# Turning the last batch's attention with VectorE and transfers, and its energies one step earlier

## What was changed

Batch 3's attention is not transposed on TensorE any more. Its softmax rows are written to `last_attn`, which lies where the turned rows of the FFN come later. VectorE turns them in 32x32 blocks (`turn_attn`), 16 transfers place the blocks in `last_attnT` (`place_attn`), and the mix of batch 3 reads them there. Both buffers share their room with the f16 halves of the FFN's input. In `place_attn` and in `place_rows` each partition now moves one run of 2 KB, where `place_rows` moved four runs of 512 bytes; so the rows within a contraction come in another order, and q of batch 3, x of batch 3 and the gate and up weights are laid in that order too. Batch 3's projections come right after batch 2's energies, and its energies ahead of batch 1's last two mix tiles; then come batch 2's transposes and the eight mix tiles of batches 2 and 3. The PSUM banks of batch 2's transposes and of the mix of batches 2 and 3 change. The order of the work on VectorE and ScalarE is written anew to fit, with the rounding of some weights moved into the FFN of batch 0 and within it. (Lines that only repeat the loops of before for batches 0 and 1 are cut.)

```diff
-        hT_all = ctxT[:, 0:LT, :].rearrange("p k (i n) -> p k i n", n=P)
+        hT_all = ctxT[:, 0:LT, :].rearrange("p i (k n) -> p i k n", n=P)
...
-        hT_hi = sb("hT_hi", [P, 2 * KT, L], F16)
-        hT_lo = sb("hT_lo", [P, 2 * KT, L], F16)
+        last_attn = ctxT[:, LT:2 * LT, :]
+        hT = sb("hT", [P, 2, KT * L], F32)
+        halves = [hT[:, i, :].bitcast(F16).rearrange("p (m k l) -> p m k l", m=2, k=KT) for i in range(2)]
+        hT_hi, hT_lo = [[h[:, m, :, :] for h in halves] for m in range(2)]
+        turned_attn = hT[:, 0, :].rearrange("p (j t c) -> p j t c", t=LT, c=32)
+        last_attnT = hT[:, 1, :].rearrange("p (i k n) -> p i k n", i=4, k=NT)
...
-        t_bank = bank[4:6] + bank[0:2]
-        e_bank = t_bank
-        mix_bank = [[bank[2], bank[3], bank[2], bank[3]]] * (NB - 1) + [[bank[2], bank[3], bank[6], bank[7]]]
+        e_bank = bank[4:6] + bank[0:2]
+        t_bank = [e_bank, e_bank, [bank[6], bank[7], bank[2], bank[6]]]
+        mix_bank = [[bank[2], bank[3], bank[2], bank[3]]] * 2 + [[bank[7], bank[3], bank[2], bank[6]]] * 2
...
             def place_rows(b):
                 sp.wait_ge(rows_turned, b * LT + LT)
-                columns = turned.rearrange("p (k g) t c -> p k g (t c)", g=4)
                 for i in range(4):
                     for g in range(4):
-                        sp.dma_start(hT_all[32 * g:32 * (g + 1), :, i, :], columns[32 * i:32 * (i + 1), :, g, :]
+                        sp.dma_start(hT_all[32 * g:32 * (g + 1), i, :, :].rearrange("p k n -> p (k n)"),
+                                     turned[32 * i:32 * (i + 1), 4 * g:4 * (g + 1), :, :].rearrange("p k t c -> p (k t c)")
                                      ).then_inc(hT_landed[b], 16)
+            def place_attn():
+                sp.wait_ge(attn_turned, NT)
+                for i in range(4):
+                    for g in range(4):
+                        sp.dma_start(last_attnT[32 * g:32 * (g + 1), i, :, :].rearrange("p k n -> p (k n)"),
+                                     turned_attn[32 * i:32 * (i + 1), 4 * g:4 * (g + 1), :, :].rearrange("p k t c -> p (k t c)")
+                                     ).then_inc(last_landed, 16)
...
             load_weights(9)
             load_column(4)
             load_weights(10)
+            load_weights(11)
+            load_column(5)
+            place_attn()
             load_xT(3)
-            load_column(5)
-            for t in range(11, 14):
-                load_weights(t)
+            load_weights(12)
             place_rows(0)
-            for t in range(14, 3 * NJ):
+            for t in range(13, 3 * NJ):
                 load_weights(t)
...
+            def turn_attn():
+                for n in range(NT):
+                    dve.wait_ge(attn_done, (NB - 1) * NT + n + 1)
+                    nc.vector.transpose(turned_attn[:, :, n, :], last_attn[:, n, :].rearrange("p (j c) -> p j c", c=32)
+                                        ).then_inc(attn_turned, 1)
             def turn_rows(b):
+                if b == 0:
+                    dve.wait_ge(attn_turned, NT)
                 for l in range(LT):
                     dve.wait_ge(norm_done, b * LT + l + 1)
...
+            magic_numbers(5)
+            round_weights(3)
+            x1_rows(1, 0)
+            for n in range(NT):
+                energy_max(2, n)
+            magic_numbers(6)
+            for l in range(3):
+                h_parts(0, l)
+            for n in range(NT):
+                invert_sum(2, n)
+            round_weights(4)
+            magic_numbers(7)
+            x1_rows(1, 1)
             last = NB - 1
-            x1_rows(last - 1, 3)
+            for n in range(NT):
+                energy_max(last, n)
+            h_parts(0, 3)
+            h_statistics(0)
+            for n in range(NT):
+                invert_sum(last, n)
+            x1_rows(1, 2)
+            turn_attn()
+            x1_rows(1, 3)
+            round_weights(6)
+            x_parts(2)
+            x_statistics(2)
+            x1_rows(2, 0)
+            turn_rows(0)
+            x1_rows(2, 1)
+            x_parts(last)
+            x_statistics(last)
+            x1_rows(2, 2)
+            magic_numbers(8)
+            round_weights(7)
+            x1_rows(2, 3)
             bound_products()
-            magic_numbers(11)
+            magic_numbers(9)
             x1_rows(last, 0)
             round_weights(9)
-            scale_products()
-            magic_numbers(12)
-            round_weights(10)
-            x1_rows(last, 1)
-            magic_numbers(13)
             for k in range(KT):
                 copy_hT_lo(0, k)
+            scale_products()
+            x1_rows(last, 1)
+            magic_numbers(10)
+            magic_numbers(11)
...
             def weights_beside(n):
                 if n == 0:
+                    round_weights(10)
+                elif n == 1:
                     round_weights(11)
+                    magic_numbers(12)
+                elif n == 3:
+                    magic_numbers(13)
+                    add_magic(12)
+                elif n == 4:
+                    subtract_magic(12)
+                    add_magic(13)
                     magic_numbers(14)
-                elif n == 1:
-                    add_magic(12)
-                elif n == 2:
-                    subtract_magic(12)
+                elif n == 5:
+                    subtract_magic(13)
+                    add_magic(14)
                     magic_numbers(15)
-                elif n == 3:
-                    round_weights(13)
-                elif n == 4:
+                elif n == 6:
+                    subtract_magic(14)
+                elif n == 7:
                     magic_numbers(16)
-                    round_weights(14)
-                elif n == 5:
                     magic_numbers(17)
-                    round_weights(15)
-                elif n == 7:
+                    add_magic(15)
+                elif n == 8:
+                    subtract_magic(15)
                     round_weights(16)
-                elif n == 8:
+                elif n == 9:
                     round_weights(17)
...
-                        if n in (1, 2):
-                            h_parts(b + 1, 2 * (n - 1))
-                            h_parts(b + 1, 2 * (n - 1) + 1)
+                        if n == 2:
+                            for l in range(LT):
+                                h_parts(b + 1, l)
                         if n == 3:
                             h_statistics(b + 1)
                         if n == 6:
                             turn_rows(b + 1)
-                        if n in (9, 10):
-                            copy_hT_lo(b + 1, 2 * (n - 9))
-                            copy_hT_lo(b + 1, 2 * (n - 9) + 1)
+                        if n == 10:
+                            for k in range(KT):
+                                copy_hT_lo(b + 1, k)
...
             def copy_qk(b, i):
                 act.wait_ge(qk_filled, b * 2 + (i + 1))
-                nc.scalar.activation([qT, kT][i][:, b % 2, :], c_bank[i][:], ACT.Identity, bias=bias[:, i:i + 1]
+                dst, src = [qT, kT][i][:, b % 2, :], c_bank[i][:]
+                if b == NB - 1 and i == 0:
+                    dst, src = by_rows(dst), src.rearrange("p (i t c) -> p i t c", i=4, t=LT)
+                nc.scalar.activation(dst, src, ACT.Identity, bias=bias[:, i:i + 1]
                                      ).then_inc(qk_done, 1)
             def exponentials(b, n):
                 act.wait_ge(max_done, b * NT + (n + 1))
-                nc.scalar.activation(attn[:, n, :], e_bank[n][:], ACT.Exp,
+                nc.scalar.activation((last_attn if b == NB - 1 else attn)[:, n, :], e_bank[n][:], ACT.Exp,
                                      bias=col(neg_max, b * NT + n), accum_out=col(exp_sum, b * NT + n)
                                      ).then_inc(exp_done, 1)
             def normalise(b, n):
                 act.wait_ge(inv_done, b * NT + (n + 1))
-                nc.scalar.activation(attn[:, n, :], attn[:, n, :], ACT.Copy, scale=col(inv_sum, b * NT + n)
+                rows = (last_attn if b == NB - 1 else attn)[:, n, :]
+                nc.scalar.activation(rows, rows, ACT.Copy, scale=col(inv_sum, b * NT + n)
                                      ).then_inc(attn_done, 1)
...
+                copy_attnT(1, k)
+            shift_weights(4)
+            shift_weights(5)
+            square_column(2)
+            for n in range(NT):
+                exponentials(2, n)
+            copy_qk(3, 0)
+            copy_qk(3, 1)
+            for n in range(NT):
+                normalise(2, n)
+            shift_weights(6)
+            square_column(3)
+            for n in range(NT):
+                exponentials(3, n)
+            for n in range(NT):
+                normalise(3, n)
+            for k in range(NT):
+                copy_attnT(2, k)
+            for l in range(LT):
```

(175 more changed lines are left out.)

## The program it belongs to

```python
def attention(x_normed, ctx):                 # x (4, 512, 512), ctx (4, 512, 256)
    query = einsum('bnc,dc->bnd', ctx, Wq) + bq          # d = 128
    key = einsum('bnc,dc->bnd', ctx, Wk) + bk
    a = softmax(einsum('bnd,bmd->bnm', query, key), axis=-1)
    return einsum('bln,bmn->blm', x_normed, a)

def ffn(h):                                   # weights rounded to float8_e4m3
    gate = silu((h @ q(gate_w)) * gate_scale)            # 512 -> 1536
    up = (h @ q(up_w)) * up_scale
    return ((gate * up) @ q(down_w)) * down_scale        # 1536 -> 512

x = x + attention(layernorm(x), ctx)
x = x + ffn(layernorm(x))
```

## Where the time went without the edit

| what | before |
|---|---|
| median of 3 runs | 350.38 us |
| the profiled execution's own time | 350.09 us |
| its span on the core | 348.3 us |
| TensorE (PE) busy | 342.3 us (98%) |
| VectorE (DVE) busy | 214.2 us (62%) |
| ScalarE (ACT) busy | 179.4 us (52%) |
| GpSimd (POOL) busy | 133.9 us (38%) |
| TensorE's share of the chain that ended last | 94% |
| granted TensorE clock, mean | 0.996 |

### Its profile

How to read it: one execution, slowest core, us unless ns; L and a number is a source line. 1 busy time by engine, 2 the same in 40 slices (tenths; PEclk the granted TensorE clock), 3 DMA queues, 4 the chain that set the end, 5 groups by cost and what they waited for, 6 DMA issues and landing times.

```text
span 348.3 us, 4334 instructions
## 1 busy us (share of the span) xinstructions
PE 342.3 (98%) x1425; PEld 159.4 (46%) x1425; DVE 214.2 (62%) x341; ACT 179.4 (52%) x270; POOL 133.9 (38%) x95
## 2 busy tenths in 40 slices
PE   8999999999999999999999999999999999999994
PEld 6454545445444444444444444444444444444441
DVE  0699897897968887646556546654653453233235
ACT  2578785696646763434477365455733323322230
POOL 1076643641000100206069825715983039970003
PEclk9999999999999999999999999999999999999998
DMA  7999795923601002200000220000013002510003
GB/s 260 426 417 410 298 398 198 358 72 75 224 11 54 0 0 67 54 0 0 2 1 0 55 68 0 1 0 0 0 44 76 2 0 90 196 75 0 0 2 120
DMA packets 17869, 35.30 MB, mean 101 GB/s; under 512 B 2112, under 2 KB 10560, under 8 KB 16064
## 3 DMA queue, kind: packets, MB, share of 16 engines
q1 hardware_dynamic: 17568, 34.76, 27.9%
q10 hardware_dynamic: 288, 0.39, 0.3%
HBM read 26.75 MB, written 4.19 MB: 89 GB/s over the span
## 4 chain that ended last, share of the span: by engine, by line
PE 94%; DVE 5%; issue 0%; DVEq 0%
PE bank L950 24%; PE bank L951 24%; PE bank L906 13%; PE bank L960 12%; PE bank L959 12%; PE bank L873 4%; PE bank L883 4%; PE bank L892 2%; PE bank L913 1%; DVE attnT L672 1%; DVE ctxT L481 1%; DVE part L402 1%; DVE x_all L474 1%; DVE attnT L677 1%; DVE magic L431 0%; DVE up_q L446 0%
## 5 line engine op out<-in xcount | busy, mean ns | idle before, releaser
L596 DVE SCALAR_TENSOR_TENSOR attn<-bank,scales,attn 128x512 f32<-128x512 f32 x48 | 36.0, 750 | 79.3 <-PE bank L951 76.8
L950 PE MATMUL bank<-hT_hi,gate_q 128*128 128x512 f16 x192 | 72.8, 379 | 0.0
L951 PE MATMUL bank<-hT_lo,gate_q 128*128 128x512 f16 x192 | 72.8, 379 | 0.0
L950 PE MATMUL bank<-hT_hi,up_q 128*128 128x512 f16 x192 | 72.8, 379 | 0.0
L951 PE MATMUL bank<-hT_lo,up_q 128*128 128x512 f16 x192 | 72.8, 379 | 0.0
L816 ACT ACTIVATE f_hi<-attn 128x512 f16<-128x512 f32 x47 | 29.6, 630 | 83.0 <-DVE attn L596 83.0
L959 PE MATMUL bank<-down_q,f_hi 128*128 (+1 forms) x188 | 71.3, 379 | 0.0
L960 PE MATMUL bank<-down_q,f_lo 128*128 (+1 forms) x188 | 71.3, 379 | 0.0
L601 DVE TENSOR_TENSOR f_lo<-attn,f_hi 128x512 f16<-128x512 f32 x47 | 44.9, 955 | 30.6 <-ACT f_hi L816 30.6
L906 PE MATMUL bank<-attnT,xT 128*128 128x512 f32 x128 | 56.5, 593 | 0.1
L813 ACT ACTIVATE attn<-bank,scales 128x512 f32<-128x512 f32 x48 | 32.7, 680 | 45.5 <-PE bank L951 45.5
(11 more groups left out here) (88 smaller groups left out, 382.8 us busy)
## 6 DMA issues: line engine op xcount, KB each, us to landing
raw<-in_w_all SPq DMA_DIRECT2D x18, 512.0 KB, 8.3
column<-in_w_cols SPq DMA_DIRECT2D x6, 1024.0 KB, 10.2
x_all<-in_x_rows SPq DMA_DIRECT2D x4, 1024.0 KB, 12.1
xT<-in_x_cols SPq DMA_DIRECT2D x4, 1024.0 KB, 8.1
ctxT<-ctxT SPq DMA_DIRECT2D x64, 64.0 KB, 2.0
out_x<-x_all SPq DMA_DIRECT2D x12, 256.0 KB, 2.0
ctxT<-in_ctx_cols SPq DMA_DIRECT2D x7, 256.0 KB, 6.0
out_x<-attnT SPq DMA_DIRECT2D x4, 256.0 KB, 2.0
```

The lines of the kernel that those rows point to most:

```text
L596: nc.vector.scalar_tensor_tensor(fused[:, q, :], gu_bank[q][1][:], col(scales, j * 2 + (IT + q)), silu[:, q, :], ALU.mult, ALU.mult).then_ ...
L950: mm(dst[:], lhsT, hT_hi[:, (b % 2) * KT + k, :], start=(k == 0), stop=False)
L951: t = mm(dst[:], lhsT, hT_lo[:, (b % 2) * KT + k, :], start=False, stop=(k == KT - 1))
```

## A guess before measuring

TensorE was taken to bound the kernel where the change acts, with VectorE and the queue off the path if they keep up. The sum: 350.38 - 1.75 - 0.5 + 0.5 = about 348.6 us, range 348.0 to 349.9.

## Measured

New time over old: 1.002, so close to no change.

The changed kernel takes 351.35 us (median of 13 runs, 350.79 to 352.21) against 350.40 us (349.97 to 351.50) for the kernel before, run beside it: a ratio of 1.002, interval 1.001 to 1.0029. It is slower by 0.2 to 0.3% (0.95 us between the medians), where 348.6 us was forecast. The profiled execution took 351.0 us, with a span of 349.2 us (348.3 before).

The account below looks back on a forecast made before the run.

Parts of the forecast that it names:

- 16 transposes off TensorE, 1.75 us saved: Attention part on TensorE: batch 3's 16 transposes leave it, minus 1.75 us; VectorE transposes and transfers replace them off the path.
- the sum's other two terms, 0.5 us each way: Beside the 1.75 us: minus 0.5 us for most of the energies wait closed, plus 0.5 us for small new waits.
- Energies one step earlier close a 0.57 us wait: Attention part: energies ahead of the mix should close most of the 0.57 us wait after batch 3's energies.
- Batch 2's transposes and first mix tile wait 0.3 us for ScalarE's copies: TensorE, batch 2: transposes and first mix tile wait for ScalarE's copies of the same banks, an estimated 0.3 us.
- A fuller VectorE costs up to 0.3 us in the feed-forward of batch 0: Batch 0's feed-forward: the more crowded VectorE adds a small new wait, up to 0.3 us.
- the low halves of batch 0 at 90 us: VectorE: they move ahead of batch 3's second row, end near 90 us and don't hold the feed-forward.
- The strongest way to slower: Batch 3's mix: late normalising on ScalarE delays attention and x; 4 us wait less 2 saved, about 352.4 us; slower: 0.07.
- turned at 63 us as counted: Batch 3's attention: turned and ready near 63 us, landed near 67, ahead of its mix at 78.8 us.
- x was expected near 73 us: Transfer queue: batch 3's x, 8.1 us behind the turned attention, lands near 73 us, ahead of 78.8 us.

## Review

### Why the prediction was wrong

The main cause: in the new order of work one of the three float8 weight pieces that GpSimd rounds (piece 8) comes late, and VectorE's queue stands behind it. VectorE prepares the piece at 78.6 us instead of 60.6, and GpSimd has it behind batch 3's layer-norm factors, whose statistics come at 78 us. So it was rounded from 80.55 to 90.36 us, where before it was finished at 75.3 us, and everything that VectorE had queued behind piece 9, which must wait for piece 8, came late. TensorE, 1.7 us ahead by then, lost 1.98 and 0.51 us at the start of the feed-forward. With piece 8 begun early on both engines and all else as in the changed kernel, the time fell from 1.002 to 0.9973 of the kernel before, by 1.65 us, and both gaps were gone from the trace. With only VectorE's preparation early nothing was won (351.52 us). GpSimd's order alone was not tried; by the trace it could win nothing, since GpSimd is busy from 78.10 us on and the piece is ready for it only at 79.27 (an estimate). So both moves together make the loss.

- **16 transposes off TensorE, 1.75 us saved: right.** The first feed-forward product began at 92.78 us instead of 94.47. With both faults of order mended (piece 8 begun early, and batch 3's x issued ahead of the attention's 16 transfers) the kernel took 348.88 us, 0.9953 of before; 0.47% of 350.4 us is 1.65 us. That this comes so near the forecast of 348.6 us is in part luck: the sum's other two terms, 0.5 us each way, cancel, and the traces show about 0.3 and 0.1 us in their places (the next two points).
- **Energies one step earlier close a 0.57 us wait: wrong.** That wait stood in the chain of waits on VectorE's side, but TensorE's timeline of the kernel before shows mix tiles all through it (24 products, 10.46 us from 68.33 us on). No TensorE time was lost there, and none could be won. What TensorE did wait before was 0.3 us behind batch 3's transposes (2.03 us from their start to the mix, against 1.74 us in batch 2), and that went with them.
- **Batch 2's transposes and first mix tile wait 0.3 us for ScalarE's copies: too much.** The mix began 1.82 us after the transposes, against 1.74 us in batch 0: 0.08 us.
- **A fuller VectorE costs up to 0.3 us in the feed-forward of batch 0: mis-sized, and the step that failed.** It was 1.98 + 0.51 us, at its start. The count followed TensorE and VectorE, and set the low halves of batch 0 at 90 us. VectorE's own work fitted: it idled 2.32 us ahead of piece 9's subtraction, waiting for GpSimd, while the high halves for the low ones were ready at 88.1 us. The low halves ended at 94.1 us, batch 3's last row tile at 98.3 us; with piece 8 begun early they ended at 91.7 and 95.8 us. GpSimd's queue was never counted, though the change moves batch 3's layer-norm factors ahead of piece 8 on it. The Trainium skill ("PSUM — Partial Sum Buffer", section "Engine vs sequencer instructions") calls the queues of ScalarE, VectorE and GpSimd strict FIFO; the trace agrees, with that 2.32 us of idle ahead of ready work.
- **Two chains hang on the late piece.** One is batch 3's row tiles on VectorE; the other runs through the scale products to ScalarE's table load (1.28 us), two weight shifts and the first silu, and ends with the first fused tile. With the row tiles alone put first, the 1.8 us wait moved from the row tile to the fused tile and the time stayed at 351.49 us. With the first silu also ahead of the shifts it was 349.75 us, although piece 8 was as late as ever. So either mends it, an early piece or shorter chains behind it, and shortening one of two nearly equal chains shows nothing.
- **The strongest way to slower named the wrong wait.** It was to be the turned attention landing late and holding batch 3's x behind it in the one queue, 4 us of wait at batch 3's mix. The softmax rows were turned at 63 us as counted, and x was expected near 73 us (the prediction's own numbers, 67 us and 8.1 us more, give 75). But the queue needs 10.17 us to issue the 16 transfers (0.64 us each), so x landed near 78.9 us (issued at 73.29, 5.6 us to landing): 0.2 us late here (batch 3's mix began 13.99 us after batch 2's, and 13.81 us after it where x was issued first), and 0.3 to 1.2 us late in the traces of four variants of the kernel. The 2.0 us to landing on the profile's page is the time of one transfer, not of 16; SyncE's timeline of the kernel before had shown 10.38 us for 16:

```profile
79.28 10.38 SPq L229 DMA_DIRECT2D ctxT<-ctxT  x16
```

In the changed kernel this wait is hidden behind piece 8: with x issued first and nothing else changed the time was 351.56 us. With piece 8 early it costs about 0.2% (0.9973 against 0.9953), an estimate from two ratios whose intervals overlap.

### What to carry to other kernels

When a diff reorders work on in-order queues, follow every queue that signals another one, the least busy engine too: an operation that waits for late data, put ahead of one whose data is early, makes the early one late. Where a gain goes missing, look for more than one chain that ends at the same place, and for the last point that they share; shortening one of them alone can show nothing. For a burst of transfers, count issue time times their number, and see what stands behind the burst: here moving a load ahead of it won about 0.2% by estimate, and nothing while another wait hid it.

### What the runs showed of the hardware that was not expected

- **VectorE operations stretched while a GpSimd operation ran.** VectorE's timeline of the changed kernel:

```profile
83.31 1.01 DVE L532 TENSOR_SCALAR bound<-bound 128x2 f32<-128x2 f32 x1
83.39 1.46 DVE L455 TENSOR_SCALAR magic<-raw 128x1024 int32<-128x1024 int32 x1
...
85.98 2.18 DVE L463 SCALAR_TENSOR_TENSOR raw<-magic,raw 128x1024 f32<-128x1024 f32 x1 [0.47 <-ACT raw L755]
```

In the kernel before they took 0.17, 0.69 and 1.22 us. The 128x2 operation ends at 84.32 us, when GpSimd's maximum ends (80.55 + 3.75 = 84.30), and the last ends at 88.16 us, 1.1 us after GpSimd's sum (84.38 + 2.70 = 87.08). On VectorE it cost nothing here, since VectorE then waited for GpSimd anyway. GpSimd's sum and subtraction took 0.33 and 0.39 us longer than before; whether for the same reason is not shown. With piece 8 begun early a 128x24 operation of VectorE took 1.96 us instead of 0.17 and ended at 84.18 us, as GpSimd's subtraction did (84.14). The Trainium skill ("SBUF — State Buffer", section "Who interferes with whom") describes a port pair that VectorE and GpSimd share, an exclusive lock for a whole instruction; the two operations that end with GpSimd's fit it, and no run here tests it by itself.
- **Some of the spread between executions lies in the first 11 us.** The first twelve products of the projections ran from 4.6 us for 5.39 us in the changed kernel's trace and for 6.44 us in that of the kernel with piece 8 early and x issued first, whose program is the same there. What makes the difference is not shown.
